# Reordering small steps of the ternary feed-forward passes and of the state-space layer in a single-core Trainium2 kernel

### What is the reference?

```python
def _L1_attn_ref(x, B, C, D):          # the state-space layer
    state = jnp.tanh(jnp.einsum('bsd,nd->bsn', x, B))
    return jnp.einsum('bsn,dn->bsd', state, C) + D * x

def _L1_ffn_ref(...):                  # the ternary layer
    g = jnp.einsum('th,ih->ti', xf, gate_w) * gate_s
    u = jnp.einsum('th,ih->ti', xf, up_w) * up_s
    hdn = jax.nn.silu(g) * u
    out = jnp.einsum('ti,hi->th', hdn, down_w) * down_s

x = x + 0.5 * _L1_ffn_ref(_layernorm(x, axis=-1), ...)
x = x + _L1_attn_ref(_layernorm(x, axis=-1), ...)
x = x + 0.5 * _L1_ffn_ref(_layernorm(x, axis=-1), ...)
```

### What does the change do?

There are three edits. In slot 2 of every ternary pass VectorE gates chunk 0 before chunk 1. In pass 6, the one behind the state-space layer, ScalarE normalises the first two tiles for pass 7 in slot 4 instead of slot 3, together with the next two. In the state-space layer one down tile is placed ahead of the fourth transposed tile, twice, and VectorE's order follows it: the fourth tile's low part comes after the first add.

```diff
--- before.py
+++ after.py
@@ -72,7 +72,7 @@
 FIRST_SUMS, LAST_SUMS = {8: 0, 9: 2}, {8: 1, 9: 3}
 
 FINISHED_BY_POOL = (0, 2, 4, 6)
-NORMS = {4: (3, 4, 5, 6), 5: (4, 5, 6, 7), 6: (3, 4, 5, 6), 7: ()}
+NORMS = {4: (3, 4, 5, 6), 5: (4, 5, 6, 7), 6: (4, 4, 5, 6), 7: ()}
 
 CONVERSIONS = {no: (3, 0, 2, 1, 4, 5, 6) if no == BEFORE_S else tuple(range(7)) for no in range(len(PASSES))}
 FIRST_CONVERSION = {5: 6, 6: 5, 7: 6}
@@ -212,8 +212,9 @@
         self.w2 += BLOCKS["S"]
 
 
-STATE_ORDER = [("up", 0, ()), ("up", 1, ()), ("turn", 2, range(TT)), ("down", 0, range(TT)), ("up first", 2, ()),
-               ("turn", 3, range(TT)), ("down", 1, range(TT)), ("up second", 2, ()), ("next", 0, range(TT)),
+STATE_ORDER = [("up", 0, ()), ("up", 1, ()), ("turn", 2, range(3)), ("down", 0, (0,)), ("turn", 2, (3,)),
+               ("down", 0, range(1, TT)), ("up first", 2, ()), ("turn", 3, range(3)), ("down", 1, (0,)),
+               ("turn", 3, (3,)), ("down", 1, range(1, TT)), ("up second", 2, ()), ("next", 0, range(TT)),
                ("up first", 3, ()), ("next", 1, range(TT)), ("up second", 3, ()), ("down", 2, range(TT)),
                ("down", 3, range(TT))]
 
@@ -1611,8 +1612,9 @@
                 silu_c11(ps, s)
                 if s and ahead:
                     hid_high(u - 1, 1)
-                if s in ps.norms:
-                    norm_pair(ps, ps.norms.index(s))
+                for k, slot in enumerate(ps.norms):
+                    if s == slot:
+                        norm_pair(ps, k)
                 for n, tile in ps.turns[s]:
                     turn_out(n, tile, plan.bank["n", n])
                 if s == ps.n - 2:
@@ -2328,7 +2330,8 @@
                 for n in range(0 if s else 1, 3):
                     extra(ps, s, n)
                 if s + 1 not in AHEAD:
-                    gated(ps, s)
+                    gated_first(ps, s)
+                    gated_second(ps, s)
                     hid_low(u, 0)
                     hid_low(u, 1)
 
@@ -2429,20 +2432,23 @@
                 finish(passes[BEFORE_S - 1], 1)
                 state_low(0, 0)
                 state_low(0, 1)
-                for half in range(2):
-                    state_stats(3, range(2 * half, 2 * half + 2))
-                    state_x_low(2, 2 * half)
-                    state_x_low(2, 2 * half + 1)
+                state_stats(3, range(0, 2))
+                state_x_low(2, 0)
+                state_x_low(2, 1)
+                state_stats(3, range(2, TT))
+                state_x_low(2, 2)
                 state_add(0, 0)
+                state_x_low(2, 3)
                 state_low(1, 0)
                 for i in range(1, TT):
                     state_add(0, i)
                 state_low(1, 1)
                 state_stats(0, range(0, 2))
-                for i in range(TT):
+                for i in range(3):
                     state_x_low(3, i)
                 state_stats(0, range(2, TT))
                 state_add(1, 0)
+                state_x_low(3, 3)
                 state_add(1, 1)
                 state_low(2, 0)
                 state_add(1, 2)
```

### What does the profiler show before the change?

How to read it: one execution, slowest core, us unless ns; L and a number is a source line. 1 busy time by engine, 2 the same in 40 slices (tenths; PEclk the granted TensorE clock), 3 DMA queues, 4 the chain that set the end, 5 groups by cost and what they waited for, 6 DMA issues and landing times.

```text
span 1705.9 us, 21742 instructions
## 1 busy us (share of the span) xinstructions
PE 1695.8 (99%) x7707; PEld 1402.5 (82%) x7707; DVE 1154.7 (68%) x1808; ACT 829.6 (49%) x1359; POOL 124.7 (7%) x185
## 2 busy tenths in 40 slices
PE   9999999999999999999999999999999999999998
PEld 7788888888888888888888888888888888888887
DVE  8887678677775655754446654447668869867866
ACT  5745544465575543434223333224556556655644
POOL 1000000000012220000000000000000143100001
PEclk9999999999999999999999999999999999999999
DMA  9776565699985000243344443444666763366666
GB/s 318 268 306 248 228 259 215 238 370 367 369 335 202 1 0 1 98 181 137 141 166 170 163 156 124 165 167 145 232 227 208 262 222 112 126 234 236 250 222 211
DMA packets 97341, 344.56 MB, mean 202 GB/s; under 512 B 10192, under 2 KB 25424, under 8 KB 91856
## 3 DMA queue, kind: packets, MB, share of 16 engines
q1 hardware_dynamic: 97232, 343.14, 55.0%
HBM read 261.83 MB, written 81.26 MB: 201 GB/s over the span
## 4 chain that ended last, share of the span: by engine, by line
PE 92%; DVE 3%; DMA 2%; SPq 1%; issue 1%; ACT 1%; POOL 0%; ACTq 0%; POOLq 0%; DVEq 0%
PE psum L560 34%; PE psum L562 29%; PE psum L564 26%; PE psum L856 2%; DMA x<-in_w2a 1%; DMA w<-w_kept 1%; SPq L704 1%; DVE xc_lo L2072 0%; DMA flat<-in_w3a 0%; PE psum L1133 0%; DVE att_lo L2041 0%; DVE fw_lo L2035 0%; DVE psum L2141 0%; SPq L663 0%; DVE sg L2145 0%
## 5 line engine op out<-in xcount | busy, mean ns | idle before, releaser
L560 PE MATMUL psum<-xc_hi,w 128*128 128x512 f32 x1544 | 605.4, 392 | 1.0 <-DVE psum L2141 0.3
L562 PE MATMUL psum<-xc_lo,w 128*128 128x512 f32 x1544 | 601.9, 390 | 0.0
L564 PE MATMUL psum<-xc_hi,w 128*128 128x512 f32 x928 | 361.8, 390 | 0.0
L560 PEld LDWEIGHTS psum<-xc_hi,w 128*128 128x128 f32 x1544 | 290.0, 188 | 64.6 <-DVE psum L2141 1.7
L562 PEld LDWEIGHTS psum<-xc_lo,w 128*128 128x128 f32 x1544 | 290.2, 188 | 58.8
L560 PE MATMUL psum<-w,hid 128*128 128x512 f32 x864 | 337.8, 391 | 0.2
L564 PE MATMUL psum<-w,hid 128*128 128x512 f32 x864 | 336.9, 390 | 0.0
L2105 DVE TENSOR_TENSOR x<-psum,x 128x512 f32<-128x512 f32 x256 | 173.2, 688 | 148.3 <-PE psum L564 147.8
L562 PE MATMUL psum<-w,hid 128*128 128x512 f32 x544 | 212.0, 390 | 0.0
L564 PEld LDWEIGHTS psum<-xc_hi,w 128*128 128x128 f32 x928 | 174.3, 188 | 36.4
L2129 DVE TENSOR_TENSOR hid<-sg,hid 128x512 fp32r<-128x512 f32 x212 | 144.3, 691 | 85.1 <-ACT hid L1449 83.2
(11 more groups left out here) (177 smaller groups left out, 2029.5 us busy)
## 6 DMA issues: line engine op xcount, KB each, us to landing
w<-w_kept SPq DMA_DIRECT2D x93, 896.0 KB, 6.8
w<-w_kept SPq DMA_DIRECT2D x130, 512.0 KB, 7.1
w<-w_kept SPq DMA_DIRECT2D x57, 640.0 KB, 4.4
w_kept<-w SPq DMA_DIRECT2D x16, 1792.0 KB, 7.4
w<-w_kept SPq DMA_DIRECT2D x93, 256.0 KB, 4.5
w_kept<-prep SPq DMA_DIRECT2D x12, 1792.0 KB, 7.7
w_kept<-w SPq DMA_DIRECT2D x16, 512.0 KB, 6.3
w_kept<-prep SPq DMA_DIRECT2D x12, 512.0 KB, 8.8
```

Of the source, the lines that this page charges most:

```text
L560: pe.matmul(out, a_hi, b_hi, start=start, stop=False, skip_group_check=onto)
L562: last = pe.matmul(out, a_hi, b_lo, start=False, stop=stop and zero == "a", skip_group_check=onto)
L564: last = pe.matmul(out, a_lo, b_hi, start=False, stop=stop, skip_group_check=onto)
```

### How long did it take before?

| | before |
|---|---|
| median time (3 runs, 1708.29 to 1708.86) | 1708.65 us |
| profiled execution, time / span | 1707.73 us / 1705.9 us |
| TensorE (PE) busy | 1695.8 us, 99% |
| VectorE (DVE) / ScalarE (ACT) busy | 1154.7 us, 68% / 829.6 us, 49% |
| chain that ended last, by engine | PE 92%, DVE 3%, DMA 2%, ACT 1%, issue 1% |
| PE's weight loads held up by DVE's write of `hid_more` (the low part of unit 2's hidden values) | 1.9 us in total, 4 times, at 1219.1, 1333.2, 1499.0 and 1613.5 us |
| start of the state-space layer's two groups of sixteen transposes | 1434.3 and 1444.7 us |
| mean granted TensorE clock | 1.0 |

### What did the forecast say?

The prediction took TensorE, busy 99% of the span, to bound the kernel, leaving only gaps between matmuls to win. Savings of 1.3 + 0.57 + 0.4 = 2.3 us gave 1706.4 us, range 1705.1 to 1707.9 us.

### Faster or slower?

About level: a run takes 0.15% less time than it did.

| | before | after |
|---|---|---|
| median time | 1708.67 us (22 runs) | 1706.30 us (22 runs) |
| ratio, 95% interval | | 0.9985 (0.9979 to 0.9992) |
| profiled execution, time / span | 1707.73 / 1705.9 us | 1705.51 / 1703.6 us |
| PE / DVE / ACT busy | 1695.8 / 1154.7 / 829.6 us | 1694.7 / 1154.4 / 830.3 us |
| chain that ended last | PE 92%, DVE 3%, DMA 2% | PE 94%, DVE 3%, DMA 1% |

The change saves 2.4 us by the medians, 0.14%. It is a real gain; its interval reaches from 0.08% to 0.21%.

A forecast was written before the change was run, and what follows sets the result against it.

The forecast's parts named there:

- The gating gaps: Slot 2, four ternary passes: gating chunk 0 first ends TensorE's wait for its low part, 0.32 us each, 1.3 us.
- The later normalisation: Pass 6, slot 3: bank W's seed no longer waits behind two normalised tiles; 0.57 us saved whole.
- four tiles in one slot: Slot 4 of pass 6: transposes come about 4 us after ScalarE is free, enough for four tiles.
- The state-space layer: Down tile before the last transposition hides two waits of 0.37 us; 0.25 counted at the first; net 0.4 us.
- given back: Later in the state-space layer, at the transposes for pass 6: about 0.2 us of the gain is lost again.
- the slack of 0.3 us behind ScalarE's normalising: Transposes for pass 6: they had only 0.3 us of slack, so about 0.2 us comes back.
- The forecast danger: Fourth tile's later low part or four normalised tiles in one slot: new waits over 1 us, 1709.5 us; no separate chance.

### Why was the prediction right, and which term of it was mis-sized?

**The main cause.** TensorE is busy 99% of the span, and the kernel got faster because five gaps in front of its matmuls closed. Four are the wait for the low part of unit 2's chunk 0, one in each ternary pass. The four matmul steps around it took 1.23 to 1.26 us before and take 0.91 us after, 1.34 us less in all. With VectorE's gating order swapped alone they take 0.90 to 0.91 us (1.36 us less in all), and the other gaps stay. The fifth, where TensorE waited in pass 6 for a PSUM bank that ScalarE seeded behind two normalised tiles, fell from 1.48 to 0.91 us, and it stays at 1.50 us in the kernel that has only the gating order: 0.57 us. It is gone once ScalarE also normalises these tiles a slot later. Together that is 1.9 us of the 2.4 measured.

**The gating gaps: right, in mechanism and size.** The forecast was 0.32 us for each of four, 1.3 us, because chunk 0's inputs were ready 0.5 us before its gate started. With chunk 0 gated first, its gate starts as soon as TensorE's product is there, 0.48 us earlier than before, and the gap is gone in all four passes.

**The later normalisation: right.** It was forecast at 0.57 us, saved whole, and that is what it gave. The danger was four tiles in one slot. ScalarE starts them 4.7 us ahead of the transposes that read them (the forecast said about 4) and needs 2.9 us, so 1.7 us are to spare.

**The state-space layer: the term that was mis-sized.** The edit puts one down tile ahead of the fourth transposed tile, twice. The forecast was 0.25 + 0.37 us won at the two places, 0.2 us given back later, 0.4 us net. The measure is the distance from the layer's first transposition to the second product behind the last transposed group:

- It was 27.28 us before and 27.34 after, and 27.26 us with the edit taken out of the change. Kernels that differ only outside the layer scatter by 0.03 us here, so the edit lost 0.05 to 0.08 us, in effect nothing, where 0.4 us was forecast.
- What was won is smaller than forecast. TensorE reaches the transposes for pass 6 20.21 us behind the first transposition, where it took 20.65: 0.44 us won, not 0.62. The wait behind each of the two groups of transposes went, as forecast: the sixteen transposes and one product step took 2.35 us and take 1.99 (the added down tile's own steps left out), 0.36 us less at each. The third down tile waits 0.23 us for VectorE's third low part. The forecast had foreseen that wait but allowed only 0.12 us for it (0.37 − 0.25). These make 2 × 0.36 − 0.23 = 0.49 us; the 0.05 us to 0.44 are not accounted for.
- What was given back is larger. The transposes for pass 6 then take 2.30 us to the first product behind them, not 1.70: a wait of 0.60 us, not 0.2. Only 0.10 us of it is regained at the second group. The step that failed is the slack of 0.3 us behind ScalarE's normalising: there was none. In the order of before, the group took 2.01 us to its second product, and with ScalarE 1.2 us earlier it takes 1.98. So when TensorE came 0.44 us sooner and ScalarE 0.16 us later (19.05 us behind the first transposition, 18.89 before), the whole 0.60 us became a wait. ScalarE does not come earlier with TensorE, because it is released by GpSimd, which works through a row of skip products of 1.3 us each with hardly a pause. GpSimd's work is a second path through the layer, as long as TensorE's.
- With GpSimd's statistics moved ahead of its last skip products, and the very last one kept off VectorE's normalisations, the same edit shortens the layer from 27.29 to 26.87 us. So the win exists, 0.42 us, and GpSimd's path took it.

**The sum.** The rows give 1.34 + 0.57 − 0.06 = 1.85 us (0.06 is how much longer the layer is, 27.34 − 27.28). The distance from the first down tile in pass 4 (1218.45 before, 1218.49 after) to the last matmul (1699.59 and 1697.76) gives nearly the same, 1.87 us: 481.14 and 479.27 us. It also holds waits for weights, which happen to be alike in these two traces (0.6 and 0.5 us). The forecast of 2.3 us was thus 0.4 too high in its mechanism, and that it came so close to the medians' 2.4 is luck. The rest of the 2.4 lies inside the interval of 1.4 to 3.6 us. In the two traces 0.47 us lies behind the last matmul (6.31 and 5.84 us to the end of the span). That tail was between 5.5 and 6.4 us in the traces of the kernels tried here, without an order that any edit explains, so it is taken for scatter, which is not shown. Whether the true gain is 1.9 or 2.4 us is not settled by these runs.

**The forecast danger.** A slower kernel through new waits of over a microsecond did not come. New waits did come, all in the state-space layer, of 0.23 and 0.60 us.

### What carries over to other kernels?

When the bottleneck engine is 99% busy, measure a gap by the distance between starts across it, multiply by how often the pattern stands in the program, and look at what its releaser did just before: here an operation nobody was waiting for had been put in front of the one PE waited for. Before booking a gain in the middle of a layer, follow the other engines' paths to the next place where they meet the bottleneck; GpSimd, 7% busy over the span, was back to back just there, and kept all that TensorE had won. Gains of 0.1% are shown by such distances over a short stretch, which agreed within 0.03 us in four kernels, not by times that scatter by several us (1704.2 to 1709.1 for the changed kernel). A long stretch is no such measure: in the kernel with the gating order alone, one wait for weights, a step of 1.62 us, hid nearly all of its gain of 1.36 us.

### What did the runs show of the hardware?

A VectorE normalisation of 128x512 float32 (`tensor_scalar`, from SBUF to SBUF) took 533 to 548 ns alone. The one that fell beside a GpSimd product of two SBUF tensors took 1414 ns, and ended 0.3 us behind the product's end. With the product moved behind the four normalisations, each took 548 ns at most. The product then stood beside a row of VectorE `tensor_tensor` instructions and took 4.54 us instead of 1.3, ending 1.1 us behind the last of them (1464.93 and 1463.79 us). So in both orders the instruction that began while the other engine was at work was held up until about when that work ended. The Trainium skill, "GPSIMD Engine Reference", section "Key points", says that GpSimd shares its SBUF interfaces with VectorE and contends with VectorE instructions in a two-port mode or with two SBUF inputs; the trace agrees that the two contend, with 0.87 us lost on one VectorE instruction and 3.2 us on one of GpSimd's.

The Trainium skill, "VectorE: DVE Perf Modes", section "The perf-mode tier table", lists float32 `tensor_scalar` in SBUF at twice the rate of `tensor_tensor`, for 2048 elements. With the 512 elements of this kernel one takes 542 ns against 688 ns, 1.27 times as fast; no run here has the longer one.

A change between transposes and products cost TensorE nothing that can be measured. Each transposition takes 0.11 us and each product step 0.23 us, so that four transposes and two steps should start 0.67 us after the first transposition; they do (1436.25 to 1436.92). The first product starts a little early (0.35 us) and the second follows it by 0.32 us. Behind a real wait it is different: the step after it took 0.34 us instead of 0.23 (1219.11 to 1219.45, and 1438.20 to 1438.54), so each gap cost about 0.11 us more than its wait.
